# Expert rows packed by halves of 128 in a fused tower of attention and a mixture of experts: 76 tiles in place of 88, on one core

## The chip, the core and the metric

The kernel runs on one core of a Trainium2 chip. The metric is the device time of one launch in microseconds. Five engines work side by side and meet through semaphores: TensorE (PE, and PEld for its weight loads), VectorE (DVE), ScalarE (ACT), GpSimd (POOL) and SyncE (SP), which only starts transfers.

## The reference, cut to what matters

```python
h = tok(x)                                   # 64 sequences of 125 tokens, 128 features
h = h + attention(layernorm(h))              # softplus weights in place of a softmax
t = layernorm(h).reshape(-1, 128)            # 8000 rows
hs = gelu(einsum('td,nfd->ntf', t, sw1) + sb1[:, None, :])      # 2 shared experts, 512 hidden
shared = einsum('ntf,ndf->td', hs, sw2) + sb2.sum(axis=0)
probs = softmax(t @ gate_w.T + gate_b)                          # 8 routed experts
top_v, top_i = top_k(probs, 2)
hr = gelu(einsum('td,efd->etf', t, rw1) + rb1[:, None, :])
oe = einsum('etf,edf->etd', hr, rw2) + rb2[:, None, :]
routed = einsum('etd,te->td', oe, cw)        # cw: top_v at the two chosen experts, else 0
h = h + shared + routed
```

So each of the 8000 rows goes through both shared experts and through two of the eight routed ones: 16,000 routed rows, which are sorted by expert.

## The kernel before, in words

**Layout.** The 64 sequences are 16 groups of 4 (`GROUP`), and the groups are three parts of 5, 6 and 5 (`PART_GROUPS`, L31). Every part has its own slots in DRAM (`x_slots`, `y_slots`, L66 and L67): expert after expert, each expert's rows rounded up to whole tiles of 256 (`TILE`). `PART_TILES` (L35, L36) is the number of tiles that a part needs at worst, made even: 28, 32 and 28, so 88 tiles, or 44 pairs. All of them are computed, filled or not.

**Attention stage.** The `pipeline` calls of each engine run the groups through projection, normalization, rotation, scores, softplus, weighted sum and the second normalization. On DVE this list also holds the routing of parts 0 and 1 (`routing`, L1223): `route_centre`, `route_first_choice`, `route_second_choice`, `route_ranks`, `route_slots` and `tile_table`. They are chains of small DVE instructions, each of which waits for the one before (`link_r`, L1128). `route_ranks` (L1174) counts each expert's rows and tiles, `route_slots` (L1188) turns ranks into slot numbers `pos`, and `tile_table` (L1207) writes the expert of each tile into `tile_ex`. For part 1 ranks and slots stand behind the pipeline, before `shift2(NG - 1)` (L1239 to L1244).

**Pairs.** Then a sequence of pairs runs (`segments`, L309): 10 shared pairs, 44 routed pairs, 22 shared pairs. A unit is one half of a pair: a shared unit takes 250 rows through one of the two shared experts, a routed unit takes one tile of 256 rows. A pair is numbered p and its two units 2p and 2p+1. For each unit PE multiplies up into `pre_ps` (`unit_up`, L697: 12 matmuls of 256 columns, high and low parts of float16 in three products), ACT applies gelu with the bias of the expert into `gel` (`gelu`, L926: four instructions), DVE splits the result into an upper half (`split_high`, L1250) and a lower half (`split_low`, L1257), and PE multiplies down (`unit_down`, L709: 24 matmuls). Routed tiles are loaded into `xr_in` by SP, turned by PE (`transpose_tile`, L724) and stored by ACT into `xr_t` (`xr_out`, L943). DVE adds the bias of the expert in `tile_output` (L1269), and SP stores the tile. `pe_step`, `act_step` and `dve_step` give each engine's order, written out by hand: in step p, PE does down of pair p, up of the second unit of pair p+1 and of the first unit of pair p+2; DVE splits the units of pair p+1. `gel`, `hhi`, `hlo` and `pre_ps` have two buffers each, taken in turn.

**Between the first pairs** stand the last group's steps and the routing of part 2: on DVE (L1318 to L1335) `x_split(NG - 1)` and `tile_table(1)` before pair step 0, then `route_centre` before step 2, `route_first_choice` before step 3, `route_second_choice` before step 4, `route_ranks` before 5, `route_slots` before 6, `tile_table` before 7 and `gates` before 8. On ACT the last second normalization, `x_norm(NG - 1)`, stands between steps -1 and 0 (L970), and `router_exp`, which loads tables twice, before step 6 (L976).

**POOL** starts one indirect DMA for each sequence and choice: 128 scatters of rows into `x_slots` (L499), then 128 gathers of results from `y_slots` (L508), in order. A part's scatters wait for its `pos`; SP's tile loads of a part wait for all its scatters (L423). The gathers of part h wait until its last pair is stored (L540), and from the ninth group on for the sums of the group eight before. DVE sums them into `h_all` (`combine`, L1276): four groups in 16 of the routed pairs, one quarter in each, beginning at `starts_early` (L1295, pair 36), and two quarters in each of the last 22 pairs; what is left comes behind the last pair, and SP stores group by group.

## Time and profile before

| what | us |
|---|---|
| median of 3 runs | 685.07 (682.99 to 688.38) |
| the profiled execution | 684.17 |
| its span, first to last instruction | 682.3 |
| what lies around the span | 1.9 |
| mean granted clock of TensorE | 0.979 of full speed |

The span is what the profile's rows cover; the execution's own time is 1.9 us more, and lies 0.9 us below the median of the runs. All rows below are from this one execution.

### The profile page before, as it was taken

What the parts mean: (1) busy time and instruction counts of PE and PEld (TensorE: products, weight loads), DVE (VectorE), ACT (ScalarE), POOL (GpSimd) and SP (SyncE); (2) the same over time, 40 slices, a digit from 0 to 9 for tenths busy, and PEclk for the clock granted to TensorE, in tenths of its full rate; (3) what the DMA queues carried; (4) which work ended last, traced back from release to release, by engine and by line L of the source; (5) the groups of instructions that cost most, each with busy time, mean ns of one, the idle gap of its engine ahead of it and who ended that gap; (6) DMA issues with size and microseconds to landing.
All of it is one profiled execution on the core that took longest, in us unless ns stands there. A gap on an engine that the chain in (4) does not pass through costs nothing.

```text
span 682.3 us, 20161 instructions
## 1 busy us (share of the span) xinstructions
PE 644.6 (94%) x7198; PEld 561.8 (82%) x7198; DVE 573.6 (84%) x1122; ACT 526.8 (77%) x1055; POOL 445.7 (65%) x349
## 2 busy tenths in 40 slices
PE   6889999899997889999999999999999999999994
PEld 5566767676765779899999999999999989999994
DVE  1468999898697679888888888889999989999996
ACT  1867877556654868988888888888888888888882
POOL 2422121126766668886888885888888888888881
PEclk9979999899998889999999999999999999999998
DMA  9767466232211111134444444444444342222222
GB/s 336 251 175 253 139 219 197 77 95 67 77 26 25 30 48 37 44 95 124 126 129 131 129 131 113 127 125 129 129 127 128 100 110 73 51 66 52 65 51 58
DMA packets 101485, 76.15 MB, mean 112 GB/s; under 512 B 20935, under 2 KB 96651, under 8 KB 101134
## 3 DMA queue, kind: packets, MB, share of 16 engines
q1 hardware_dynamic: 79680, 57.15, 27.8%
q0 software_dynamic: 20544, 16.68, 9.9%
q8 instruction: 62, 1.02, 0.6%
q10 hardware_dynamic: 1166, 1.03, 0.5%
q14 instruction: 33, 0.27, 0.1%
HBM read 39.19 MB, written 35.36 MB: 109 GB/s over the span
## 4 chain that ended last, share of the span: by engine, by line
PE 71%; DVE 18%; ACT 4%; issue 3%; DMA 2%; ACTq 1%; DVEq 0%; POOL 0%
PE y_ps L717 10%; PE y_ps L718 9%; PE y_ps L719 9%; PE pre_ps L704 9%; PE pre_ps L703 9%; PE pre_ps L705 9%; DVE flow L1071 4%; PE y_ps L566 4%; PE xp_ps L733 3%; DVE st L1034 2%; DMA flow<-in_rowb 2%; PE pre_ps L639 2%; PE xp_ps L631 2%; ACT flow L932 2%; DVE flow L1262 2%
## 5 line engine op out<-in xcount | busy, mean ns | idle before, releaser
L932 ACT ACTIVATE flow<-pre_ps,b,down 128x256 f32<-128x256 f32 (+1 forms) x608 | 292.6, 562 | 30.3 <-PE pre_ps L705 11.2
L508 POOL DMA_INDIRECT rows_all<-y_slots,pos x128 | 207.2, 1618 | 42.3 <-issue 38.4
L499 POOL DMA_INDIRECT x_slots<-rows_all,pos x128 | 189.6, 1481 | 54.1 <-issue 42.7
L717 PE MATMUL y_ps<-whi,flow 128*128 (+1 forms) x1216 | 217.2, 222 | 6.4 <-DVE flow L1262 6.3
L718 PE MATMUL y_ps<-wlo,flow 128*128 (+1 forms) x1216 | 215.5, 221 | 0.0
L719 PE MATMUL y_ps<-whi,flow 128*128 (+1 forms) x1216 | 215.5, 221 | 0.0
L1262 DVE SCALAR_TENSOR_TENSOR flow<-flow,up 128x1024 f16<-128x1024 f32 (+1 forms) x152 | 192.4, 1265 | 0.4
L1255 DVE TENSOR_SCALAR flow<-flow,up 128x1024 f16<-128x1024 f32 (+1 forms) x152 | 124.0, 816 | 44.3 <-ACT flow L932 31.8
L717 PEld LDWEIGHTS y_ps<-whi,flow 128*128 128x128 f16 (+1 forms) x1216 | 140.0, 115 | 12.8 <-DVE flow L1262 7.8
L718 PEld LDWEIGHTS y_ps<-wlo,flow 128*128 128x128 f16 (+1 forms) x1216 | 140.2, 115 | 1.0
L719 PEld LDWEIGHTS y_ps<-whi,flow 128*128 128x128 f16 (+1 forms) x1216 | 140.3, 115 | 0.0
L703 PE MATMUL pre_ps<-xr_t,whi 128*128 128x256 f16 x352 | 95.9, 273 | 0.0
L704 PE MATMUL pre_ps<-xr_t,whi 128*128 128x256 f16 x352 | 95.9, 273 | 0.0
L705 PE MATMUL pre_ps<-xr_t,wlo 128*128 128x256 f16 x352 | 95.9, 273 | 0.0
L703 PE MATMUL pre_ps<-xt_all,whi 128*128 128x250 f16 x256 | 69.7, 272 | 0.0
L704 PE MATMUL pre_ps<-xt_all,whi 128*128 128x250 f16 x256 | 69.7, 272 | 0.0
L705 PE MATMUL pre_ps<-xt_all,wlo 128*128 128x250 f16 x256 | 69.5, 271 | 0.0
L946 ACT ACTIVATE xr_t<-xp_ps 128x512 f16<-128x512 f16 x88 | 52.5, 597 | 17.3 <-PE xp_ps L733 16.8
L485 POOL TENSOR_TENSOR ve<-mv,epsc 125x4 f32<-125x4 f32 x16 | 3.2, 201 | 91.5 <-DVE mv L1041 91.3
L831 ACT ACTIVATE flow<-h_all,sh,rs 125x128 f32<-125x128 f32 x64 | 26.3, 482 | 37.3 <-DVE sh L1061 37.3
L1071 DVE SCALAR_TENSOR_TENSOR flow<-pre_ps,colb,rope 128x500 f32<-128x500 f32 x64 | 45.0, 723 | 1.0 <-PE pre_ps L601 0.6
L1034 DVE BATCH_NORM_STATS2 st<-h_all 125x6 f32<-125x128 f32 x128 | 27.9, 280 | 19.9 <-ACT h_all L850 18.3
(177 smaller groups left out, 1115.1 us busy)
## 6 DMA issues: line engine op xcount, KB each, us to landing
x_slots<-zeros SPq DMA_DIRECT2D x44, 256.0 KB, 4.7
xr_in<-x_slots SPq DMA_DIRECT2D x88, 128.0 KB
y_slots<-flow SPq DMA_DIRECT2D x88, 128.0 KB
flow<-in_x SPq DMA_DIRECT2D x8, 750.0 KB, 5.2
h_all<-in_x SPq DMA_DIRECT2D x12, 375.0 KB, 5.0
out<-h_all SPq DMA_DIRECT2D x16, 250.0 KB
rows_all<-in_rw SPq DMA_DIRECT2D x1, 2048.0 KB, 13.2
x_slots<-rows_all,pos POOLq DMA_INDIRECT x128, 3.2
```

What stands on the lines that cost most here:

```text
L499: nc.gpsimd.indirect_dma_start(x_slots[h], bass.IndirectOffsetOnAxis(ap=pos[0:T, b, k:k + 1], axis=0), rows_all[0:T, b, :], None).then_inc ...
L508: nc.gpsimd.indirect_dma_start(gat[0:T, g % GBUF, b, k, :], None, y_slots[h], bass.IndirectOffsetOnAxis(ap=pos[0:T, g * GROUP + b, k:k + 1 ...
L703: nc.tensor.matmul(dst, hi, x_hi, start=True, stop=False)
L704: nc.tensor.matmul(dst, hi, x_lo, start=False, stop=False)
L705: last = nc.tensor.matmul(dst, lo, x_hi, start=False, stop=True)
L717: nc.tensor.matmul(dsts[t], h, hi, start=first and f == 0, stop=False)
L718: nc.tensor.matmul(dsts[t], h, lo, start=False, stop=False)
L719: last = nc.tensor.matmul(dsts[t], l, hi, start=False, stop=final and f == FC - 1 and (first or t == 1))
L932: last = nc.scalar.activation(gel[:, par, f * TILE:f * TILE + n], pre_ps[:, par, f // 2, (f % 2) * TILE:(f % 2) * TILE + n], ACT.Gelu, bia ...
L1071: nc.vector.scalar_tensor_tensor(rparts[:, n].rearrange("p (b t) -> p b t", t=T), src[:, 0:GT].rearrange("p (b t) -> p b t", t=T), colb[:, ...
L1255: nc.vector.tensor_scalar(high, g, up[:, 1:2], None, ALU.mult).then_inc(s_hhi, 1)
L1262: nc.vector.scalar_tensor_tensor(low, g, up[:, 1:2], high, ALU.mult, ALU.subtract).then_inc(s_hlo, 1)
```

## The change

Sizes, and the numbers that steer the tile table. `PART_TILES` becomes 24, 28 and 24: 76 tiles, 38 routed pairs. `MAXT` becomes 24 in place of 12.

```diff
-PART_TILES = [(n * T * TOP + E * (TILE - 1)) // TILE for n in PART_B]
-PART_TILES = [n + n % 2 for n in PART_TILES]
+PART_HALVES = [(n * T * TOP + E * (P - 1)) // P for n in PART_B]
+PART_TILES = [-(-n // (2 * SUB)) * 2 for n in PART_HALVES]
+MIXED = E // SUB
...
-MAXT = -(-MAXB * T // TILE)
+MAXT = -(-MAXB * T // P // SUB) * SUB
```

An expert's rows are now rounded up to halves of 128. An expert with an odd number of halves puts its first half into one of four mixed tiles (`MIXED`) at the start of the part's slots, two experts to a tile; its other halves fill whole tiles. The mixed tiles are the first units of the part's first four pairs.

```diff
+        def is_mixed(n, par):
+            return par == 0 and any(first <= n < first + MIXED for first in PART_PAIR[:PARTS])
...
             def slot_rows(slots, n, par):
                 h = sum(n >= k for k in PART_PAIR[1:PARTS])
-                return slots[h][bass.ds(((n - PART_PAIR[h]) * 2 + par) * TILE, TILE), :].rearrange("(s p) n -> p s n", p=P)
+                local = n - PART_PAIR[h]
+                tile = local + par * MIXED if local < MIXED else local * 2 + par
+                return slots[h][bass.ds(tile * TILE, TILE), :].rearrange("(s p) n -> p s n", p=P)
```

A mixed tile is multiplied by two experts' weights, half by half: up in 24 matmuls of 128 columns, gelu in 8 instructions, the output in two. (`cols` and `e` hold two experts there, one elsewhere; the addresses of both are made ahead.)

```diff
                 for f in range(FC):
-                    dst = pre_ps[:, par, f // 2, (f % 2) * TILE:(f % 2) * TILE + n]
...
+                    for t, col in enumerate(cols):
+                        dst = pre_ps[:, par, f // 2, (f % 2) * TILE + t * m:(f % 2) * TILE + (t + 1) * m]
+                        xh, xl = x_hi[:, t * m:(t + 1) * m], x_lo[:, t * m:(t + 1) * m]
+                        hi, lo = part(0, 0, col, f), part(1, 0, col, f)
...
+                    for t, col in enumerate(cols):
+                        last = nc.scalar.activation(gel[:, par, f * TILE + t * m:f * TILE + (t + 1) * m],
...
+                if len(e) == SUB:
+                    for t in range(SUB):
+                        last = nc.vector.scalar_tensor_tensor(
+                            y_out[:, par, t:t + 1], y[:, t:t + 1], yscale[:, 0:1], b2[:, bass.ds(e[t], 1), :], ALU.mult, ALU.add)
```

The routing chains grow, in all three parts:

```diff
-                link_r(nc.vector.tensor_reduce(te[0:T, 1], full, X, ALU.add))
+                link_r(nc.vector.tensor_reduce(te[0:T, 0], full, X, ALU.add))
+                link_r(nc.vector.tensor_reduce(te[0:T, 1], full.rearrange("p e (n k) -> p e n k", k=SUB)[:, :, :, 1], X, ALU.add))
...
-                link_r(nc.vector.tensor_tensor_scan(te[0:T, 2], keep[h][0:T, 0, 0:E], te[0:T, 1], 0.0, ALU.mult, ALU.add))
-                link_r(nc.vector.tensor_tensor(te[0:T, 3], te[0:T, 2], te[0:T, 1], ALU.subtract))
-                link_r(nc.vector.scalar_tensor_tensor(A, over_b(te[0:T, 3], nb), float(TILE), A, ALU.mult, ALU.add))
...
+                link_r(nc.vector.scalar_tensor_tensor(odd, pairs, -float(SUB), halves, ALU.mult, ALU.add))
+                link_r(nc.vector.tensor_tensor_scan(odd_sum, ones, odd, 0.0, ALU.mult, ALU.add))
+                link_r(nc.vector.tensor_tensor_scan(pair_sum, ones, pairs, 0.0, ALU.mult, ALU.add))
+                link_r(nc.vector.tensor_scalar(filled, singles_const[0:T, 0:E:SUB], odd_sum[:, E - 1:E], None, ALU.is_lt))
+                link_r(nc.vector.tensor_reduce(singles, filled, X, ALU.add))
+                link_r(nc.vector.scalar_tensor_tensor(first, pair_sum, singles, pairs, ALU.add, ALU.subtract))
+                link_r(nc.vector.scalar_tensor_tensor(shift, pairs, -float(SUB), odd_sum, ALU.mult, ALU.add))
+                link_r(nc.vector.tensor_tensor(shift, shift, odd, ALU.subtract))
+                link_r(nc.vector.scalar_tensor_tensor(shift, first, -float(SUB), shift, ALU.mult, ALU.add))
+                link_r(nc.vector.scalar_tensor_tensor(C, over_b(pairs, nb), float(TILE), A, ALU.mult, ALU.is_le))
+                link_r(nc.vector.scalar_tensor_tensor(A, over_b(first, nb), float(TILE), A, ALU.mult, ALU.add))
+                link_r(nc.vector.scalar_tensor_tensor(C, over_b(shift, nb), float(P), C, ALU.mult, ALU.mult))
+                link_r(nc.vector.tensor_tensor(A, A, C, ALU.add))
```

`tile_table` had 5 instructions and has 14: the end of each expert's whole tiles, a compare and a count for the tiles, the same for the eight single halves, three more for validity and for the second expert, one that adds the first, and five copies.

The upper half of gelu is taken by a form with two tensor inputs until pair step `starts_early` (now 30), and as before from there on:

```diff
-                nc.vector.tensor_scalar(high, g, up[:, 1:2], None, ALU.mult).then_inc(s_hhi, 1)
+                if alone:
+                    last = nc.vector.tensor_scalar(high, g, up[:, 1:2], None, ALU.mult)
+                else:
+                    factor = up[:, 1:2].rearrange("p (f n) -> p f n", f=1).to_broadcast([P, g.shape[1], n])
+                    last = nc.vector.tensor_tensor(high, g, factor, ALU.mult)
+                last.then_inc(s_hhi, 1)
...
-                        split_high(p * 2 + 2 + par, par, 2 * T if shared else TILE, shared)
+                        split_high(p * 2 + 2 + par, par, 2 * T if shared else TILE, shared, p >= starts_early)
```

The last group's second normalization and its followers move by one pair, on DVE (below), on ACT (`x_norm` before step 1, `x_t_out` before 2, `logits_out` before 3) and on PE (`t2` before 2, `lg` before 3):

```diff
             units(dve_step, -2, 0)
+            tile_table(1)
+            units(dve_step, 0, 1)
             x_split(NG - 1)
-            tile_table(1)
-            units(dve_step, 0, 2)
+            units(dve_step, 1, 3)
             route_centre(PARTS - 1)
-            units(dve_step, 2, 3)
+            units(dve_step, 3, 4)
             route_first_choice(PARTS - 1)
-            units(dve_step, 3, 4)
             route_second_choice(PARTS - 1)
             units(dve_step, 4, 5)
```

## Rows read from the trace of the kernel before

**Rows 1.** the page, busy time and share of the span of each engine

```profile
PE 644.6 (94%) x7198; PEld 561.8 (82%) x7198; DVE 573.6 (84%) x1122; ACT 526.8 (77%) x1055; POOL 445.7 (65%) x349
```

**Rows 2.** windows: length, busy us (instructions) of each engine, clock, DMA share, GB/s

```profile
230.60:293.80 63.20, 57.98 (x724) 52.42 (x722) 54.48 (x88) 52.85 (x109) 50.45 (x34) 0.97 0.17 44
340.00:360.00 20.00, 20.00 (x282) 19.05 (x279) 17.28 (x21) 17.63 (x36) 16.65 (x12) 1.00 0.46 126
```

**Rows 3.** instructions grouped by line with shapes apart; busy us, mean ns, idle before

```profile
L932 ACT ACTIVATE flow<-pre_ps,b,down 128x256 f32<-128x256 f32 x352 | 170.2, 564 | 13.5 <-PE pre_ps L705 1.1
...
L831 ACT ACTIVATE flow<-h_all,sh,rs 125x128 f32<-125x128 f32 x64 | 26.3, 482 | 37.3 <-DVE sh L1061 37.3
...
L1255 DVE TENSOR_SCALAR flow<-flow,up 128x750 f16<-128x750 f32 x64 | 47.7, 746 | 14.7 <-PE y_ps L719 11.5 <-ACT flow L932 3.0
...
L1091 DVE TENSOR_TENSOR flow<-flow 128x500 f32<-128x500 f32 x16 | 11.1, 693 | 0.6
...
L1287 DVE SCALAR_TENSOR_TENSOR h_all<-rows_all,gatev,h_all 125x128 f32<-125x128 f32 x128 | 38.2, 342 | 0.0
```

**Rows 4.** timeline of POOL, then DVE, 395 to 402 us; start, duration, engine

```profile
395.77 1.23 POOL L499 DMA_INDIRECT x_slots<-rows_all,pos  x1 [0.30 <-issue]
397.31 1.62 POOL L499 DMA_INDIRECT x_slots<-rows_all,pos  x1 [0.30 <-issue]
399.23 1.99 POOL L499 DMA_INDIRECT x_slots<-rows_all,pos  x1 [0.30 <-issue]
...
395.88 0.47 DVE L1272 SCALAR_TENSOR_TENSOR flow<-y_ps,yscale,b 128x256 f32<-128x256 f32 x1
396.27 1.27 DVE L1262 SCALAR_TENSOR_TENSOR flow<-flow,up 128x1024 f16<-128x1024 f32 x1
397.82 0.75 DVE L1255 TENSOR_SCALAR flow<-flow,up 128x1024 f16<-128x1024 f32 x1 [0.28 <-ACT flow L932]
398.49 0.48 DVE L1272 SCALAR_TENSOR_TENSOR flow<-y_ps,yscale,b 128x256 f32<-128x256 f32 x1
...
401.63 0.47 DVE L1272 SCALAR_TENSOR_TENSOR flow<-y_ps,yscale,b 128x256 f32<-128x256 f32 x1
```

**Rows 5.** timeline of ACT in the same stretch, and PE starting a unit's down

```profile
395.79 1.94 ACT L932 ACTIVATE flow<-pre_ps,b,down 128x256 f32<-128x256 f32 x4
397.92 0.60 ACT L946 ACTIVATE xr_t<-xp_ps 128x512 f16<-128x512 f16 x1 [0.20 <-PE xp_ps L733]
...
398.96 0.22 PE L717 MATMUL y_ps<-whi,flow 128*128 x1
```

**Rows 6.** timeline of DVE, part 0: slots and tile table among attention work

```profile
148.18 0.17 DVE L1191 TENSOR_TENSOR te<-te 125x8 f32<-125x8 f32 x1
148.38 0.32 DVE L1192 SCALAR_TENSOR_TENSOR work<-te,work 125x160 f32<-125x160 f32 x1
...
150.01 0.68 DVE L1096 SCALAR_TENSOR_TENSOR flow<-xp_ps,flow 125x500 f32<-125x500 f32 x1
...
161.73 0.68 DVE L1096 SCALAR_TENSOR_TENSOR flow<-xp_ps,flow 125x500 f32<-125x500 f32 x1 [0.74 <-ACT flow L825]
```

**Rows 7.** timeline of DVE: longer waits in the first pairs, first routed output

```profile
236.81 0.52 DVE L1109 CAST rows_all<-flow 125x512 f16<-125x512 f32 x1 [2.24 <-ACT flow L839]
...
251.67 0.33 DVE L1151 TENSOR_TENSOR logits_and_second<-logits_and_second,gateb 125x160 f32<-125x160 f32 x1 [1.70 <-ACT logits_and_second L870]
...
280.25 0.74 DVE L1255 TENSOR_SCALAR flow<-flow,up 128x750 f16<-128x750 f32 x1 [1.33 <-ACT flow L932]
...
300.87 0.47 DVE L1272 SCALAR_TENSOR_TENSOR flow<-y_ps,yscale,b 128x256 f32<-128x256 f32 x1
```

**Rows 8.** timeline of POOL (a scatter, the last gather), then the last DVE work

```profile
230.22 1.25 POOL L499 DMA_INDIRECT x_slots<-rows_all,pos  x1 [0.23 <-issue]
...
666.71 1.19 POOL L508 DMA_INDIRECT rows_all<-y_slots,pos  x1 [0.30 <-issue]
...
674.60 2.70 DVE L1287 SCALAR_TENSOR_TENSOR h_all<-rows_all,gatev,h_all 125x128 f32<-125x128 f32 x10
```

More of the change, by code:

```diff
@@ L954, in act_step @@
                 if "routed" in (kind1, kind2):
-                    experts = experts_of(mybir.EngineType.Activation, n1 - 1 if kind1 == "routed" else n2 - 2, 2, 4)
+                    experts = experts_of(mybir.EngineType.Activation, n1 - 1 if kind1 == "routed" else n2 - 2, 3, 6)
                 for par in range(2):
@@ L1191, in route_slots @@
-                link_r(nc.vector.tensor_tensor(te[0:T, 3], te[0:T, 2], te[0:T, 1], ALU.subtract))
-                link_r(nc.vector.scalar_tensor_tensor(A, over_b(te[0:T, 3], nb), float(TILE), A, ALU.mult, ALU.add))
+                halves, pairs, odd, odd_sum, pair_sum, first, shift = (te[0:T, n] for n in range(7))
+                filled, singles = te[0:T, 7, 0:MIXED], te[0:T, 7, MIXED:MIXED + 1]
+                ones = keep[h][0:T, 0, 0:E]
+                link_r(nc.vector.scalar_tensor_tensor(odd, pairs, -float(SUB), halves, ALU.mult, ALU.add))
@@ L1207, in tile_table @@
             def tile_table(h):
                 tiles, t0 = PART_TILES[h], sum(PART_TILES[:h])
[L1209 to L1212 removed]
+                pairs, odd_sum, first, end = (te[0:1, n] for n in (1, 3, 5, 8))
@@ new lines, in tile_table @@
+                by_single, valid = (single_ex[:, n] for n in range(2))
+                ids = singles_const[0:1]
+                link_r(nc.vector.tensor_tensor(end, first, pairs, ALU.add))
+                passed_by(end[:, 0:E - 1], tile_ids[0:1, 0:tiles], tile_exf[:, 0:tiles])
+                passed_by(odd_sum[:, 0:E - 1], ids, by_single)
+                link_r(nc.vector.tensor_scalar(valid, ids, odd_sum[:, E - 1:E], None, ALU.is_lt))
+                link_r(nc.vector.tensor_tensor(by_single, by_single, valid, ALU.mult))
@@ L1215, in tile_table @@
                     row += t0 // 2
-                    last = nc.vector.tensor_copy(tile_ex[:, row:row + tiles // 2, lo:hi], by_pair[:, :, k:k + hi - lo])
-                    if lo < 3:
+                    link_r(nc.vector.tensor_copy(tile_ex[:, row:row + tiles // 2, lo:hi], by_pair[:, :, k:k + hi - lo]))
+                for column, row in ((0, 2), (5, 0)):
+                    row += t0 // 2
+                    last = nc.vector.tensor_copy(tile_ex[:, row:row + MIXED, column], second_exf[:])
+                    if column == 0:
```

138 lines of the change are left out of this document (81 added, 57 removed).

## The prediction, as put on record before the change was run

> **What bounds the kernel now.** The busy shares come first: PE is busy for 94% of the span, DVE for 84%, ACT for 77% and POOL for 65% [rows 1]. That is a mean over stages, so the windows are next. Of the two in [rows 2] the second lies in the routed pairs: PE has no idle time there (20.00 of 20.00 us) at the full clock, while DVE has 17.3 and ACT 17.6. PE is the bound, and a routed pair costs what PE needs: DVE's outputs for the same half of two pairs in a row start at 395.88 and 401.63, so 5.75 us [rows 4]. The first window covers DVE's work of pair steps -1 to 8. PE is busy for 58.0 of 63.2 us and DVE for 54.5, and neither is full: they wait for each other, and DVE's routing chains lie between. In the attention stage DVE sits on the cycle of each group: behind part 0's slots its next work starts with no wait (150.01), behind the tile table it waits 0.74 us for ACT [rows 6].
>
> POOL is the engine that an average hides. From 230.22 until 667.90 it starts 97 scatters and 128 gathers almost without a pause; the last gather ends 14.4 us before the span does, and the last sums start at 674.60 [rows 8]. If PE gets faster, this chain is next. How fast it runs depends on DVE: a scatter beside only DVE's output and lower half takes 1.23 us (395.77), one beside the upper half at 397.82 takes 1.62, and one that meets the upper half too takes 1.99 (399.23) [rows 4]. Three starts to a pair, 5.75 / 3 = 1.92 us each.
>
> **The tiles.** 44 routed pairs become 38. Each pair removed was bound by PE, so 6 x 5.75 = 34.5 us go. The shared pairs stay, and so does the tail behind the last one.
>
> **Routing chains.** A small link costs 0.20 us from start to start and one of 160 elements 0.35 (0.32 and the gap) [rows 6]. `route_slots` has nine small links for two and four wide ones for one: 7 x 0.20 + 3 x 0.35 = 2.45 us, 2.6 with part 1's 192 elements. `route_ranks` compares and counts twice as many elements and counts once more: 0.5. `tile_table` has nine more links: 9 x 0.20 - 0.1 = 1.7. For part 0 slots and ranks cost all of their 2.95, as nothing waits behind them now, and the table 1.7 - 0.74 = 0.95: 3.9 us together. The ends are 2 (another engine sets some of the cycle) and 4.7. Part 1's ranks I take at nothing, since DVE waits for the last group's products there, or 0.5 without that cover; its slots stand right ahead of the first split, 2.6 in full.
>
> **The first pairs.** Between 230.6 and 293.8 DVE gains table(1), ranks, slots and table of part 2, 1.7 + 0.5 + 2.45 + 1.7 = 6.35, and the new upper halves of 20 shared units. For their price I use the two-input row of 500 elements, 0.69 us [rows 3], and 0.32 for 160 [rows 6], a slope of 1.1 ns: 0.97 for 750 elements in place of 0.75, so 20 x 0.22 = 4.4. Together 10.75. DVE has 8.7 us of idle time there to take some of it [rows 2]. Of its three long waits the third, 1.33 us for ACT's table loads, is filled by the longer slots. The first two, 2.24 for the last norm and 1.70 for its logits [rows 7], come from ACT doing a gelu and more before it gets there, while DVE has one unit less work. The move by a pair keeps that order, so I expect both again, one pair later, some 3.5 us; the move itself I take at nothing, between -2.2 (a wait gone) and +1 (a new one). DVE then needs 54.5 + 10.75 + 3.5 = 68.7 in place of 63.2: 5.5 us more. If all other idle time goes it is 2, if all stays 10.75. With the slots of part 1: 8.1.
>
> **Two-input form in the routed pairs.** 42 routed units get it. At 1024 elements the slope gives 0.69 + 524 x 1.1 ns = 1.27, and the lower half, which has two inputs and 1024 elements, takes 1.27 [rows 4]. The next instruction starts 0.08 before the end (397.82 and 0.75, then 398.49). A unit on DVE is then 1.19 + 0.40 + 1.27 = 2.86 us against PE's 2.875. It just fits, and I take it at nothing. At the other end, 0.1 us over for each unit makes 4 us.
>
> The Trainium skill (VectorE: DVE Perf Modes, the section on the TRN2 errata) gives (N+151)/0.96 ns for such an fp32 instruction, an estimate of 1.22 us at 1024; by that a unit would have 0.06 us to spare rather than 0.015, and the sum would be the same.
>
> **Mixed tiles.** Twelve units, the first of four pairs in each part. On ACT eight gelus of 128 columns stand for four of 256. Four of 256 take 1.94 and one 0.56, so they start 0.46 apart [rows 3, 5]; the 128-wide activation is 0.08 shorter, so 7 x 0.38 + 0.48 = 3.14, which is 1.2 more. ACT is busy for 17.63 / 20 x 5.75 = 5.07 us of a pair, with this 6.27, or 0.52 over PE's pair, 2.1 after four of them. PE starts a unit's down at 398.96, 1.42 us after its lower half is ready (396.27 + 1.27 = 397.54) [rows 4, 5], so that much lag is free; the new form takes 0.5 of it in parts 0 and 1. That leaves about 1 us for each part, 3 us in all. The dear end is no gain from narrower gelus: 7 x 0.46 + 0.56 = 3.78, 1.16 over for each pair, 3.7 a part, 11 us. The cheap end is all under cover, 0. The second output instruction (0.34 for 128 elements [rows 3]) and PE's 24 narrow matmuls for 12 wide ones over the same columns are smaller than ACT's excess and beside it; PE's extra addresses are made by its sequencer, whose cost no row shows: 0, or up to 0.3 a unit, 4 us, if it is late.
>
> The Trainium skill (ScalarE: Activation LUTs, What ACT_TABLE_LOAD costs) speaks against splitting the gelus: it gives a fixed 280 ns and 93 more for a second pointer operand, less 93 of overlap, so an estimate of 0.39 for each start at 128 columns; the sum would grow by at most 1 us.
>
> **POOL after the change.** Until pair step 30 DVE no longer takes the one-input form, so an operation should cost 1.23 to 1.25 plus a 0.30 gap, 1.53 for 1.92. The chain comes to the same scatter 6 us later, at 236. Now 437.7 - 225 x 1.92 = 6 us of it are pauses; I take 10, and 97 x 1.53: scatters end near 394. The first routed output is at 300.87 [rows 7]; pair step 30 is 20 pairs behind it, with the 12 us from above and 2 of mixed tiles near 430, so some 20 gathers fit before it. The other 108 at 1.92 take 207 us, so the last ends near 637, and DVE needs it some 14 us before the end, near 649. I take no cost. Part 2's first tiles are needed 26 pairs after the first ones, near 456, long after all scatters.
>
> **Sum.** 684.2 (the profiled execution: span 682.3 and 1.9 around it) - 34.5 + 3.9 + 8.1 + 3.0 = 664.7. That execution is 0.9 us below the median of 685.07; I forecast 665.
>
> **Rivals.**
> (a) POOL becomes the bound and the kernel gets slower. If scatters and gathers keep 1.92 us whatever form DVE uses, the chain starts 6 us later and ends at 674, and the tail of 14.4 makes a span of 688, 690 in all, for all that PE saves. It decides from a mean of (649 - 236) / 225 = 1.84 us for each of the 225 starts, pauses included; now it is 437.7 / 225 = 1.95, and I expect (637 - 236) / 225 = 1.78. For it: how full POOL is. Against it: the 1.23 beside a two-input lower half. With half of the speed-up the chain ends near 660 and the time is 675.
> (b) DVE or ACT becomes the bound in the routed pairs: 0.1 us a unit over (4) and the dear end of the mixed tiles (11 rather than 3), 664.7 + 4 + 8 = 677.
> (c) The additions are hidden: 2 for part 0, 2 + 2.6 at the first pairs, nothing for mixed tiles: 684.2 - 34.5 + 6.6 = 656.
> (d) The change doesn't save six pairs, as PE waits elsewhere for tiles or results: the gain is halved, 682.
>
> **How the numbers follow.** Forecast (660 to 670) 0.52, (a) 0.04 in full and 0.06 by half, (b) 0.15, (c) 0.19, (d) 0.04. Leaving out the tails gives 655 to 677 for 8 in 10. A measurement of this kernel tells about 1% from no change: faster by over 1% (under 678) 0.92, within it 0.04, slower 0.04.
>
> **What would show it.** Routed pairs still 5.75 us apart and 38 of them; DVE's upper half at 1.2 to 1.27 us until the sums, then 0.75 to 1.0; scatters at 1.2 throughout; ACT waiting for nothing in the mixed pairs and PE idle near them for 1 us a part; the first routed output 12 us later than 300.87; the last gather well ahead of the last sums. I am wrong if POOL's last gather ends beside the last sums, if PE idles in plain routed pairs, or if the first routed output comes less than 8 or more than 16 us later.

## The result, and the profile after

The kernel is slower: 703.98 us (698.88 to 704.66) against 684.36 (682.99 to 688.38), a ratio of 1.0266, interval 1.0224 to 1.0308. The profiled execution took 704.66 us, its span is 702.8. I had forecast 665, within 655 to 677. Of all launches behind the numbers below one is left out: one of the four of e13 took 2132 us, and no trace of it was kept.

The page of after, busy time and share of each engine:

```profile
PE 626.1 (89%) x6862; PEld 535.1 (76%) x6862; DVE 577.3 (82%) x1158; ACT 508.8 (72%) x1043; POOL 416.2 (59%) x349
```

Beside [rows 1] PE has 18.5 us less busy time and the span has grown by 20.5. No other engine has filled up; ACT and POOL have less to do than before. So the first question is what PE waits for. The windows (length, busy us of each engine, clock, DMA share, GB/s), the first two those of [rows 2]:

```profile
230.60:293.80 63.20, 53.21 (x601) 47.26 (x599) 56.17 (x115) 45.37 (x93) 47.80 (x35) 0.90 0.16 39
340.00:360.00 20.00, 19.10 (x266) 17.60 (x267) 17.31 (x20) 15.53 (x31) 16.04 (x14) 1.00 0.45 123
```

In routed pairs PE was busy for 20.00 of 20.00 us and is now for 19.10. The view of waits (total us, times, longest) shows where; the kernel before has no "issue" row for the routed downs but one of 0.2 us:

```profile
PEld y_ps L739 <- issue: 32.5, 36, 2.8
...
PE y_ps L739 <- issue: 16.0, 26, 2.6
```

"Issue" means that nothing in the records held the engine: no semaphore, no DMA. L739 is the first matmul of a down. In a pair's first down it stands behind the load of the pair's experts into registers and a block of address operations, which PE's sequencer (the part that reads the program and feeds the engine) carries out. The timeline of PE shows one such wait at the head of most pairs, here first in pairs with a mixed tile, then in plain ones:

```profile
324.23 0.22 PE L739 MATMUL y_ps<-whi,flow 128*128 x1 [2.64 <-issue]
...
333.05 0.22 PE L739 MATMUL y_ps<-whi,flow 128*128 x1 [1.24 <-issue]
339.98 0.22 PE L739 MATMUL y_ps<-whi,flow 128*128 x1 [1.02 <-issue]
...
364.83 0.22 PE L739 MATMUL y_ps<-whi,flow 128*128 x1 [0.32 <-issue]
370.96 0.22 PE L739 MATMUL y_ps<-whi,flow 128*128 x1 [0.23 <-issue]
377.25 0.22 PE L739 MATMUL y_ps<-whi,flow 128*128 x1 [0.38 <-issue]
```

And DVE had long done its part. Its timeline in the first mixed pair and in a plain one, the counterpart of [rows 4] and of the last row of [rows 7]:

```profile
318.33 0.60 DVE L1338 SCALAR_TENSOR_TENSOR flow<-y_ps,yscale,b 128x128 f32<-128x128 f32 x2
318.85 1.28 DVE L1325 SCALAR_TENSOR_TENSOR flow<-flow,up 128x1024 f16<-128x1024 f32 x1
...
321.80 1.28 DVE L1325 SCALAR_TENSOR_TENSOR flow<-flow,up 128x1024 f16<-128x1024 f32 x1
326.47 1.23 DVE L1317 TENSOR_TENSOR flow<-flow,up 128x1024 f16<-128x1024 f32 x1 [3.40 <-PE y_ps L741]
327.61 0.60 DVE L1338 SCALAR_TENSOR_TENSOR flow<-y_ps,yscale,b 128x128 f32<-128x128 f32 x2
...
364.35 0.48 DVE L1341 SCALAR_TENSOR_TENSOR flow<-y_ps,yscale,b 128x256 f32<-128x256 f32 x1
366.37 1.22 DVE L1317 TENSOR_TENSOR flow<-flow,up 128x1024 f16<-128x1024 f32 x1 [0.35 <-PE y_ps L741]
367.51 0.48 DVE L1341 SCALAR_TENSOR_TENSOR flow<-y_ps,yscale,b 128x256 f32<-128x256 f32 x1
...
370.57 0.48 DVE L1341 SCALAR_TENSOR_TENSOR flow<-y_ps,yscale,b 128x256 f32<-128x256 f32 x1
```

From 318.33 to 327.61 is one pair, 9.28 us. From 364.35 to 370.57 is a plain one, 6.22. A pair took 5.75 before. The down that PE began at 324.23 reads the lower half of 318.85, which ended at 320.13; even that of 321.80, for the pair's second unit, was done at 323.08.

The stretch from the first routed output (before 300.87, after 318.33) to the first shared output behind the routed units (555.79 and 575.84) took 254.9 us for 44 pairs and takes 257.5 for 38. I call it the routed stretch below: six pairs fewer, and no time saved. The rest of the 20 us comes ahead of it. The windows of this stretch, before and after:

```profile
300.87:555.79 254.92, 254.79 (x3539) 242.31 (x3537) 225.11 (x302) 223.46 (x444) 206.48 (x129) 1.00 0.46 124
318.33:575.84 257.51, 232.72 (x3178) 214.85 (x3176) 210.31 (x278) 202.69 (x424) 188.73 (x135) 0.97 0.42 111
```

At the old pace the work of 38 pairs would keep PE busy for 254.79 x 38 / 44 = 220.0 us. It is busy for 232.7 and idle for 24.8. So of the 37.5 us above 220.0 a third is not idle time: the same matmuls take 12.7 us longer, and the granted clock is 0.97 in place of 1.00. Of the idle time 16.0 us are the "issue" waits above. Another 8.2, in four mixed pairs, are put down to DVE's lower half, as here:

```profile
386.30 1.28 DVE L1325 SCALAR_TENSOR_TENSOR flow<-flow,up 128x1024 f16<-128x1024 f32 x1
...
390.97 0.22 PE L739 MATMUL y_ps<-whi,flow 128*128 x1 [1.80 <-DVE flow L1325]
```

But the half that this down reads is that of 386.30, done at 387.58. The one named ended at 390.65 and belongs to the pair's second unit. It is the same in the other three. So these waits are PE's own as well.

What I had priced on the other engines came out near its price. By line and shape (busy, mean ns, idle before), against [rows 3], and the timeline of POOL, against [rows 4] and [rows 8]:

```profile
L1317 DVE TENSOR_TENSOR flow<-flow,up 128x1024 f16<-128x1024 f32 x42 | 51.5, 1225 | 25.8 <-PE y_ps L741 19.4 <-ACT flow L958 5.5
L958 ACT ACTIVATE flow<-pre_ps,b,down 128x128 f32<-128x128 f32 x96 | 34.9, 469 | 2.1 <-PE pre_ps L727 2.1
L1317 DVE TENSOR_TENSOR flow<-flow,up 128x750 f16<-128x750 f32 x20 | 18.7, 935 | 0.9 <-ACT flow L958 0.8
```

```profile
368.94 1.28 POOL L518 DMA_INDIRECT x_slots<-rows_all,pos  x1 [0.30 <-issue]
370.53 1.18 POOL L518 DMA_INDIRECT x_slots<-rows_all,pos  x1 [0.30 <-issue]
...
659.61 2.30 POOL L527 DMA_INDIRECT rows_all<-y_slots,pos  x1 [0.30 <-issue]
```

Two inputs cost 0.935 us at 750 elements (I had 0.97) and 1.225 at 1024 (1.27). In the routed pairs, from 320 to 400 us, scatters average 1.27 us beside 1.60 before; I had 1.23 to 1.25 throughout, but from 240 to 300 they still average 1.46 (1.53 before). The last gather ends at 661.9, 41 us ahead of the end of the span, so POOL is not the bound.

### The profile page after: what moved, and what is told of

The parts are those of the page before. It is cut to its first block, busy times and chain, and to the rows that moved or that the text cites. A ratio compares the mean times of both kernels' runs of the same rounds, so it can differ in the third digit from the quotient of the medians.

```text
span 702.8 us, 19381 instructions
## 1 busy us (share of the span) xinstructions
PE 626.1 (89%) x6862; PEld 535.1 (76%) x6862; DVE 577.3 (82%) x1158; ACT 508.8 (72%) x1043; POOL 416.2 (59%) x349
## 4 chain that ended last, share of the span: by engine, by line
PE 63%; DVE 20%; issue 7%; ACT 5%; DMA 2%; ACTq 1%; DVEq 1%; POOL 0%
PE y_ps L739 10%; PE y_ps L741 8%; PE y_ps L740 8%; PE pre_ps L725 7%; PE pre_ps L726 7%; PE pre_ps L727 7%; DVE flow L1097 4%; PE y_ps L585 3%; PE xp_ps L755 2%; DMA flow<-in_rowb 2%; DVE st L1060 2%; DVE flow L1325 2%; ACT flow L958 2%; PE pre_ps L658 2%; PE xp_ps L650 2%
## 5 line engine op out<-in xcount | busy, mean ns | idle before, releaser
L958 ACT ACTIVATE flow<-pre_ps,b,down 128x256 f32<-128x256 f32 (+2 forms) x608 | 281.3, 547 | 39.2 <-PE pre_ps L727 19.5
L739 PE MATMUL y_ps<-whi,flow 128*128 (+1 forms) x1120 | 204.5, 225 | 37.2 <-DVE flow L1325 19.6
L518 POOL DMA_INDIRECT x_slots<-rows_all,pos x128 | 172.5, 1348 | 56.5 <-issue 42.4
L741 PE MATMUL y_ps<-whi,flow 128*128 (+1 forms) x1120 | 203.4, 224 | 0.0
L740 PE MATMUL y_ps<-wlo,flow 128*128 (+1 forms) x1120 | 203.2, 223 | 0.0
L1325 DVE SCALAR_TENSOR_TENSOR flow<-flow,up 128x1024 f16<-128x1024 f32 (+1 forms) x140 | 177.2, 1266 | 0.4
L739 PEld LDWEIGHTS y_ps<-whi,flow 128*128 128x128 f16 (+1 forms) x1120 | 132.5, 118 | 50.5 <-issue 32.5
L741 PEld LDWEIGHTS y_ps<-whi,flow 128*128 128x128 f16 (+1 forms) x1120 | 132.9, 119 | 0.0
L1317 DVE TENSOR_TENSOR flow<-flow,up 128x1024 f16<-128x1024 f32 (+1 forms) x62 | 70.2, 1132 | 26.7 <-PE y_ps L741 19.4
L1314 DVE TENSOR_SCALAR flow<-flow,up 128x750 f16<-128x750 f32 (+1 forms) x78 | 60.3, 773 | 33.7 <-PE y_ps L741 21.5
L725 PE MATMUL pre_ps<-xr_t,whi 128*128 128x256 f16 (+1 forms) x352 | 88.0, 262 | 0.0
L726 PE MATMUL pre_ps<-xr_t,whi 128*128 128x256 f16 (+1 forms) x352 | 87.7, 261 | 0.0
L727 PE MATMUL pre_ps<-xr_t,wlo 128*128 128x256 f16 (+1 forms) x352 | 87.5, 261 | 0.0
```

The source lines that it names most:

```text
L518: nc.gpsimd.indirect_dma_start(x_slots[h], bass.IndirectOffsetOnAxis(ap=pos[0:T, b, k:k + 1], axis=0), rows_all[0:T, b, :], None).then_inc ...
L725: nc.tensor.matmul(dst, hi, xh, start=True, stop=False)
L726: nc.tensor.matmul(dst, hi, xl, start=False, stop=False)
L727: last = nc.tensor.matmul(dst, lo, xh, start=False, stop=True)
L739: nc.tensor.matmul(dsts[t], h, hi, start=first and f == 0, stop=False)
L740: nc.tensor.matmul(dsts[t], h, lo, start=False, stop=False)
```

## The experiments

Besides whole times I read two stretches from the profiles. A is the time from the first split (230.60 before, 238.02 after) to the first routed output. B is the routed stretch. Both are steadier than a whole time, because the start of any of these kernels scatters: the first group's `h_all` comes between 61.1 and 66.7 us whatever the edit, and all that follows moves with it.

| run | us | ratio to before (interval) | A | B |
|---|---|---|---|---|
| before | 684.4 | | 70.3 | 254.9 (44 pairs) |
| after | 704.0 | 1.0266 (1.0224 to 1.0308) | 80.3 | 257.5 (38) |
| e1_rows6 | 701.2 | | 70.6 | 271.1 (44) |
| e2_load6 | 704.1 | | 71.4 | 277.4 (44) |
| e3_pe_single | 684.1 | | 79.0 | 238.5 |
| e4_aligned | 705.4 | | 80.3 | 259.4 |
| e5_lean | 694.9 | 1.0148 (1.0101 to 1.0195) | 80.0 | 248.3 |
| e6_before_lean | 685.7 | 1.0017 (0.9991 to 1.0044) | 71.5 | 254.8 (44) |
| e7_rows8 | 683.0 | | 79.0 | 237.1 |
| e8_lean_rows8 | 681.1 | 0.9953 (0.9927 to 0.9979) | 79.0 | 235.1 |
| e9_narrow_one | 674.5 | 0.9847 (0.9811 to 0.9882) | 78.6 | 229.7 |
| e10_wide_addr | 674.1 | 0.9849 (0.9790 to 0.9907) | 78.2 | 227.5 |
| e11_one_input | 677.9 | 0.9909 (0.9879 to 0.9939) | 77.6 | 235.3 |
| e12_norm_as_before | 683.5 | 0.9988 (0.9967 to 1.0009) | 81.5 | 234.7 |
| e13_ahead | 675.7 | 0.9874 (0.9826 to 0.9922) | 77.3 | 228.8 |
| e14_before_ahead | 684.9 | 0.9997 (0.9975 to 1.0018) | 70.7 | 254.8 (44) |
| e15_before_links | 692.9 | 1.0118 (1.0074 to 1.0161) | 78.0 | 254.8 (44) |

Times are medians, A and B come from the one execution that was traced. Runs without an interval ran once. Before took 685.8 beside e1 to e4, and in the median 684.3 beside e5 to e8, 684.6 beside e9 to e12, 685.7 beside e13 to e15; the ratios are to these. B scatters by little: before, e6, e14 and e15 all have 254.8 or 254.9. A scatters more: it lies between 70.3 and 71.5 in the five kernels with the old chains and no links added (before, e1, e2, e6, e14), so a difference of less than about a microsecond says nothing.

**e1 and e2: the row of the expert table alone.** The change makes a row of `tile_ex` six numbers instead of four, and a plain pair loads columns 1 to 4. e1 puts that row into the kernel before:

```
-        tile_ex = sb("tile_ex", [1, NTILES // 2 + 2, 4], I32)
+        tile_ex = sb("tile_ex", [1, NTILES // 2 + 2, 6], I32)
...
-                tile_ex[0:1, bass.ds(n + 2, 1), lo:hi].rearrange("p n k -> p (n k)"), engines=[engine],
+                tile_ex[0:1, bass.ds(n + 2, 1), lo + 1:hi + 1].rearrange("p n k -> p (n k)"), engines=[engine],
```

> The kernel before with rows of six numbers in the tile table and its four experts in columns 1 to 4, so that a load starts 4 bytes into a row of 24 in place of at a row of 16. Nothing else changes. Theory A (the load of experts takes longer when it does not lie on its old boundary, and TensorE's sequencer, which does it at the head of every routed pair, is then late): plain routed pairs at 6.0 to 6.1 us in place of 5.75, TensorE idle 0.3 us at the head of each pair, time 684 + 44 x 0.3 = 697. Theory B (the plain pairs of the changed kernel are slower by VectorE's two-input form or by what the mixed pairs leave behind): pairs stay at 5.75, time 684.

In e2 PE also loads all six numbers:

```
+            if engine == mybir.EngineType.PE:
+                _, values = nc.values_load_multi_w_load_instructions(
+                    tile_ex[0:1, bass.ds(n + 2, 1), 0:6].rearrange("p n k -> p (n k)"), engines=[engine],
...
+                return values[1:5]
```

> As the run before it, and TensorE loads all six numbers of a row in each pair and uses the middle four; no more addresses are computed. Theory A (a load costs by where it lies and how long it is): the gap at the head of a pair grows beyond that of the four-number load, to 0.6 us or more, pairs at 6.3 or more, time 710. Theory C (the mixed pairs are slow by their doubled addresses and matmuls, 14 more register operations on either side, not by the load): as in the run with four numbers, within 3 us.

The layout alone costs the kernel before 16 us, all of it in B: 271.1 - 254.9 = 16.2, 0.37 a pair. The view of waits of e1 shows the row that before lacks:

```profile
PEld y_ps L717 <- issue: 19.8, 42, 0.8
PE y_ps L717 <- issue: 7.9, 30, 0.5
```

The same number of instructions, the same matmuls, four numbers loaded: the only difference is where they lie. The edit moves the numbers that the other engines load too, but the idle time is PE's, at the first matmul behind its own load. Theory A holds, with somewhat more than it asked for (pairs of 6.16 us on average). Two more numbers, for PE alone (e2), add 6.3 us to B, 0.14 a pair; as such a load also begins 4 bytes earlier, this is not the price of the length alone. The pairs are the 6.3 us of theory A, the total (704.1) is short of its 710.

**e3: one expert for a mixed tile, on PE only.** It leaves out the second expert's products; ACT and DVE do their mixed work as in after.

```
-                              [e * F for e in down_experts(n, par, experts)], True, True)
+                              [e * F for e in down_experts(n, par, experts)[:1]], True, True)
```
(and so in the up and in the three calls of `addresses`)

> The changed kernel with TensorE taking a mixed tile as a whole one: the first expert's weights alone, 12 wide matmuls up, one set of addresses. ScalarE's eight gelus, VectorE's two outputs and the six-number loads stay. It leaves out the second expert's products of the mixed tiles. Theory C (addresses and narrow matmuls make TensorE late): most of the 25 to 30 us that the mixed pairs lose come back, time 675 to 683. Theory D (ScalarE's eight gelus or the longer load make them slow): less than 8 us come back, time 697 or more.

B falls from 257.5 to 238.5, with pairs near a mixed tile mostly at 6.1 to 6.9 us; the total, 684.1, is 1.1 above the range of theory C. So ACT's eight gelus and DVE's second output, which stay, are not what makes a mixed pair 7.4 to 9.3 us (the last of each part 6.8 or 6.9); PE's own part is.

**e4: the plain load back on 16 bytes** (rows of 12 numbers, every column moved by 3).

```
-                tile_ex[0:1, bass.ds(n + 2, 1), first:last].rearrange("p n k -> p (n k)"), engines=[engine],
+                tile_ex[0:1, bass.ds(n + 2, 1), first + 3:last + 3].rearrange("p n k -> p (n k)"), engines=[engine],
```

> The changed kernel with rows of 12 numbers in the tile table, all columns moved by three, so that the four-number loads of plain pairs start on a multiple of 16 bytes again; the six-number loads stay off it. Theory A: the plain routed pairs go from 6.1 back to 5.75 us, 26 x 0.3 = 8 us less, time 696. Theory B: no change, 704.

Plain pairs fall back to 5.7 to 5.9. But the load of a mixed pair now begins 12 bytes into its row, and these pairs mostly take 7.9 to 10.2 us; B ends where it was. So where a mixed pair's load begins matters as well, and more than in a plain pair.

**e5 and e6: addresses that nobody uses.** Ahead of each up, `addresses(0, ...)` makes eight slice addresses, but the up uses these slices as the stationary operand, with another start, and makes its own eight between its matmuls. e5 takes the calls out of after, e6 out of before:

```
-                        if kind1 == "routed":
-                            addresses(0, up_experts(n1, 1, experts))
                         up_step(p * 2 + 3, kind1, n1, 1, experts)
```

> The kernel after without the two calls of addresses(0, ...) ahead of the ups: an up computes its eight (mixed: sixteen) slice addresses in registers a second time anyway, so 16 of the 56 register operations of a routed pair go, and of a mixed one 24 of 84; every matmul stays. Theory S (TensorE's sequencer is the late part wherever a pair is over 5.75 us, and it pays for register operations): routed pairs fall towards 5.8 us, first routed output to first shared output 235 to 245 us instead of 257.5, the whole kernel 682 to 692. Theory L (the sequencer is held by the load of the experts alone, not by operations): 257 us stays, within 3. Theory N (the narrow matmuls of mixed tiles cost it on the engine itself): plain pairs may fall, mixed ones stay at 8 to 9 us, total 695 to 700.

> The kernel before with the same two calls left out. There the sequencer had no idle time ahead of a down, so by theories S, L and N all alike the time stays within 1 per cent of before (routed pairs 5.75 us). If it falls by more than 1 per cent, the sequencer was already a bound before the change, and the 5.75 us of a routed pair was not a price of the matmuls.

B falls by 9 in after, to 248.3, between the ranges of theory S (235 to 245) and theory L (254 or more); plain pairs take about 6.0 us and mixed ones still 7.1 to 8.5. It falls by nothing in before. PE's sequencer has room in a routed pair of before for what is wasted on it, and none once the load is late. The 9 are not all the sequencer's own time: the granted clock over B went from 0.97 to 0.99 with them.

**e7 and e8: rows of eight numbers.** Columns 1 to 4 stand first, the second experts behind them, so every load of PE begins on 32 bytes; e8 has e5's edit too.

```
+            place = {1: 0, 2: 1, 3: 2, 4: 3, 0: 4, 5: 5}
+            places = [place[c] for c in range(lo, hi) if wide or 0 < c < 5]
+            first, last = min(places), max(places) + 1
```

> The kernel after with rows of eight numbers: the four that a plain pair needs stand in columns 0 to 3, the second experts in 4 and 5, so that each load begins on 32 bytes. Computes the same. Theory A (a load that does not begin on its boundary is what is late in plain pairs, and the same in mixed ones): plain pairs 5.8 us, and mixed ones, whose load was off by 8 or 12 bytes in the runs before, 7 to 8 instead of 8 to 9; total about 690. Theory S alone: plain pairs 5.8, mixed ones as they were (8 to 9), total 696 to 700.

> Both edits together: rows of eight numbers and no addresses ahead of the ups. Theory S with A: nearly all of the lost time comes back, routed pairs 5.75 with mixed ones under 6.7, first routed output to first shared output 222 to 228 us, total 670 to 675, faster than both kernels. Theory N: mixed ones 7 to 8 us, total 683 to 690.

This is the largest single cause: B falls from 257.5 to 237.1 with the same instructions. Plain pairs are 5.75 again and mixed ones 6.8 to 7.5 instead of 7.4 to 9.3. The window of e7's routed stretch:

```profile
316.98:554.10 237.12, 222.75 (x3178) 211.01 (x3176) 211.16 (x277) 202.67 (x424) 188.78 (x131) 1.00 0.45 120
```

Beside after, PE idles 10.4 us less and is busy 10.0 us less for the same matmuls, at a granted clock of 1.00 in place of 0.97. How much of the 10.0 is the clock and how much are matmuls that waited for the sequencer one by one isn't separated; in e1 PE is busy 6.9 us longer than in before with the clock at 1.00 in both. The window 318.3 to 346, after and then e8, shows where the clock fell, beside a PE with more idle time:

```profile
318.30:346.00 27.70, 22.69 (x308) 20.85 (x305) 20.50 (x27) 20.16 (x45) 20.33 (x16) 0.94 0.39 103
```

```profile
318.30:346.00 27.70, 26.13 (x374) 24.59 (x372) 25.34 (x30) 23.15 (x48) 20.30 (x15) 1.00 0.44 118
```

With the load in place the wasted operations are worth 2 us (235.1), not the 9 of e5. My theory expected nearly all of the loss back from e8, and that is not so: mixed pairs keep 1.25 us over a plain one, and 681.1 in all lies between the 670 to 675 of one theory and the 683 to 690 of the other. PE's timeline of e8 in two of them:

```profile
377.87 0.22 PE L741 MATMUL y_ps<-whi,flow 128*128 x1 [1.09 <-issue]
377.92 0.22 PE L742 MATMUL y_ps<-wlo,flow 128*128 x1
377.98 0.22 PE L743 MATMUL y_ps<-whi,flow 128*128 x1
...
385.08 0.22 PE L741 MATMUL y_ps<-whi,flow 128*128 x1 [1.28 <-issue]
```

The excess is this wait. All of PE's waits in B of e8 are of this kind, 12.1 us in 12 places, and none is for ACT or DVE. So ACT's eight gelus, the whole of my price for a mixed tile, cost nothing here.

**e9 and e10: more matmuls, or more addresses?** Both start from e8 and both leave out the second expert's share of the up product. e9 keeps 24 narrow matmuls but makes one expert's addresses; e10 takes 12 wide matmuls and makes the second expert's addresses unused, in a block behind them. The call of e9 and that of e10:

```
+                            [e * F for e in up_experts(n, par, experts)[:1]], 1 + is_mixed(n, par))
...
+                            [e * F for e in up_experts(n, par, experts)[:1]])
+                    for e in up_experts(n, par, experts)[1:]:
+                        for f in range(FC):
+                            for w in range(2):
+                                pe.lower_ap(part(w, 0, e * F, f))
```

> The kernel of e8_lean_rows8 with one edit in the ups of the twelve mixed tiles: the 24 matmuls stay narrow (128 columns), but both halves take the slices of the first expert, whose eight addresses are computed once (leaves out the second expert's share of the up product). Register operations 1760 to 1640, matmuls as they were. Theory M (what is left of a mixed pair's excess, 7.0 against 5.75 us, is the number of narrow matmuls: with 24 in the up as in the down, TensorE's sequencer no longer gains on the engine during an up): mixed pairs stay at 6.8 to 7.1 us. Theory R (register operations): they fall to 6.2 to 6.5.

> The kernel of e8_lean_rows8 with the other half of the same edit: the ups of mixed tiles take 12 matmuls of 256 columns with the first expert's slices, and the second expert's eight addresses are computed but not used (leaves out the second expert's share of the up product). Register operations stay 1760, matmuls 144 fewer. Theory M: mixed pairs 5.8 to 6.2 us, routed stretch 222 to 226 us instead of 235. Theory R: they stay at 6.6 to 7.0.

Both fell between my two theories, with mixed pairs mostly at 6.0 to 7.0 and 5.8 to 6.9 us: B is 229.7 and 227.5, so 5.4 and 7.6 of the 15 us that were left. What the two have in common is neither the number of matmuls nor the number of operations, but that ten operations fewer stand between the matmuls of a mixed up. That made a new theory, which e13 tests. Between e9 and e10, 144 matmuls less and ten operations more in each of twelve ups are worth 2.2 us.

The Trainium skill (TensorE: Matmul & The Clock Gate, Wait — 56ns, not 53.3ns?) says that matmuls of 128 columns start 55.6 ns apart at the full clock. The starts at 377.87, 377.92 and 377.98 above agree, 0.055 apart on average. The 256-column matmuls of the same timeline start 0.11 apart. So a narrow matmul leaves half the time of a wide one for what the sequencer has to do beside it.

**e13 and e14: the same addresses, made ahead.** One argument makes the block ahead of the up give the addresses that the up uses; the number of operations is that of e8. e13 is e11 (below) with the calls of `addresses` ahead of the ups back in and with this argument; e14 is the kernel before with the argument.

```
-                            pe.lower_ap(part(w, k, e * F, f))
+                            pe.lower_ap(part(w, k, e * F, f), for_matmul_weights=k == 0)
```

> The kernel of e11_one_input, but the eight (mixed: sixteen) slice addresses of each up are computed in one block ahead of it, as those of each down are, instead of one by one between its matmuls; the count of register operations stays 1760. e9 and e10 took 10 operations or 12 matmuls out of an up and each gave 5 to 8 us, while e8 took out 24 that stood in a block and gave 2. Theory B (an operation between matmuls, whose result the next matmul needs, costs the sequencer far more than one in a block): mixed pairs 6.0 to 6.4 us instead of 6.9, routed stretch 225 to 229 us, total 667 to 672. Theory C (each operation costs the same wherever it stands): 235 us, total 677 to 679.

> The same edit in the kernel before: the addresses ahead of its ups become the ones that the ups use. There the sequencer is hidden in every routed pair, so both theories give no change beyond 1 per cent, pairs of 5.75 us.

Mixed pairs of 6.7 to 7.9 us become 6.1 to 6.8 (the last pair of each part aside), and B falls from 235.3 to 228.8, as theory B wanted. In that B is one plain pair of 9.18 us. PE idles 2.38 us in it, and this time the trace names another engine:

```profile
442.39 0.61 DVE L1358 SCALAR_TENSOR_TENSOR h_all<-rows_all,gatev,h_all 125x128 f32<-125x128 f32 x2 [3.18 <-DMA rows_all<-y_slots,pos]
442.92 1.28 DVE L1327 SCALAR_TENSOR_TENSOR flow<-flow,up 128x1024 f16<-128x1024 f32 x1
...
444.34 0.22 PE L741 MATMUL y_ps<-whi,flow 128*128 x1 [2.38 <-DVE flow L1327]
```

The first sum of routed results waits 3.18 us for POOL's gathers. The lower half behind it, which the down of 444.34 reads, comes late, and PE waits for that. No other run has this wait. The first sum needs the first eight gathers. In e8 the eighth starts at 424.5 and the sum at 440.24; here it starts at 438.6, as scatters average 1.62 us from 320 to 400 us, where e8 has 1.35. So POOL is next in line when the pairs get faster. The one-input form, which e13 has from e11, brings it nearer: in e11, with slower pairs, scatters average 1.48 us there. With the pair behind it, which is shorter, this adds 2.7 us to B. e13 with the two-input form was not run.

The total, expected at 667 to 672, is 675.7, and its interval overlaps that of e11. So the gain is shown in the pairs and not in the whole time. In before the edit does nothing, as expected.

**e11 and e12: the two-input form and the last norm,** each undone in e8, the norm by the `units(...)` splits that PE, ACT and DVE have in the kernel before.

```
-                if alone:
+                if True:
```

```
-            units(act_step, -1, 1)
+            units(act_step, -1, 0)
             x_norm(NG - 1)
```

> The kernel of e8_lean_rows8 with the upper halves in the one-input form everywhere (TENSOR_SCALAR instead of TENSOR_TENSOR, same numbers). If the two-input form is worth nothing here (my prediction's step), routed stretch and total stay within 0.5 per cent. If the one-input form, which the combine's scatters and gathers on GpSimd overlap with, were late anywhere, scatters go from 1.2 to 1.5 us and the first routed output or part 2's slots come later; total up by over 1 per cent.

> The kernel of e8_lean_rows8 with the last norm, its transposes and its logits at the places where the kernel before has them (one pair earlier). The first routed output comes at 312.4 us in e8 and 300.9 before; part 0's and part 1's longer chains account for 5 to 7 of the 11.5. If the later norm costs the other part: first routed output 307 to 309, total 3 to 5 us less. If the norm's place is worth nothing: within 1.5 us. If the later norm takes waits out that the longer chains would bring: later than 313.

B stays within 0.4 us in both. The one-input form takes 1.4 us off A, not much more than A scatters. With it scatters from 320 to 400 us average 1.48 us in place of 1.35, and over the whole execution 1418 ns beside 1400 in e8; in e11 nothing waits for them. The norm a pair later seems worth having: its old place makes A 2.5 longer, as the third reading wanted, and the ratios are 0.9988 and 0.9953 (their intervals overlap a little).

**e15: the chains' links alone, in the kernel before** (9, 2, 12 and 9 copies).

```
+            def more_links(n, rows):
+                for _ in range(n):
+                    link_r(nc.vector.tensor_copy(te[0:rows, 0], te[0:rows, 1]))
```

> The kernel before with 32 more small links on DVE (copies of one row of te to another, waited for as the others are) where the change adds its own behind the first split: 9 behind part 1's table, 2, 12 and 9 behind part 2's ranks, slots and table, some 6.4 us of DVE. From the first split to the first routed output before takes 70.3 us, and with the change 77.6 (e11, one-input form) to 80.3. My prediction let DVE's 8.7 us of idle time there take some of the chains and all of ACT's table wait: 72 to 73 us. Theory I (each link stands on the critical path there, and idle time takes none): 76 to 77.

The copies took 2.3, 0.4, 3.1 and 2.1 us, 7.9 together by the timeline of DVE, two of its rows here:

```profile
280.40 3.07 DVE L1203 COPY te<-te 125x8 f32<-125x8 f32 x12
...
289.27 2.12 DVE L1203 COPY te<-te 1x8 f32<-1x8 f32 x9
```

A grew by 7.7 us, from 70.3 to 78.0; beside the 71.5 of e6, the longest A with the old chains, it is 6.5. Links added there cost nearly their whole length, and idle time takes little of it. With them the granted clock over A is 0.93 in place of 0.98, so part of the price may be the clock. B did not move.

## Why the prediction was wrong, step by step

**Where the 40 us lie.** The profiled execution took 704.7 us, and the sum was 664.7. The routed stretch should have been 254.9 - 34.5 + 3.0 = 223.4 and was 257.5: 34.1 us. A should have grown by 5.5 and grew by 10.0: 4.5 us. The rest, 1.4, lies ahead of the first split and behind the routed stretch. So the step that failed is the one that let a routed pair cost what the engine PE needs, 5.75 us, and put PE's sequencer at "0, or up to 0.3 a unit, 4 us".

**What bounds the kernel.** "PE is the bound, and a routed pair costs what PE needs" was read from a PE that is busy for 20.00 of 20.00 us. That was right of the engine and said nothing of its sequencer, which ran just ahead of it. e1 shows how near: a load of the same four numbers from another address makes the average pair 0.37 us longer. A full engine row is no proof that what feeds it has room.

**The tiles, -34.5.** Right where the rest lets it be seen: with the load in place plain pairs are 5.75 and there are 38 of them.

**Mixed tiles, +3 (0 to 11).** This step failed. I priced ACT's eight gelus and put PE's addresses at "0, or up to 0.3 a unit, 4 us, if it is late". Thirty-eight pairs at the old pace would have taken 254.9 x 38 / 44 = 220.1, and B is 257.5, so 37.4 us over. Of these the load's place carries 20.4 (e7), the unused addresses 2.0 (e8), and address operations between narrow matmuls 6.5 or more (e11 to e13). The 8.7 left stand in the trace of e13: "issue" waits of 3.6 us in mixed pairs, the 2.4 for the late gather, and PE busy for 222.5 us in place of 220.0. What the "issue" waits still consist of, the number of operations, the narrow matmuls or the longer load, no run separates. ACT's excess, which was my +3, is not among them: in B PE waits for ACT in neither e8 nor e13. These sizes hold in this order of edits: e3 and e5 show that each is dearer while the load is late (19 and 9), and part of the 20.4 goes with the granted clock (e7).

**The load of the experts.** No term of my sum had it. I went through each instruction that the change adds and not through the data layout that it changes under an instruction it keeps: `experts_of` reads the same four numbers in a plain pair. It is the largest term of the case, and e1 shows it in the kernel before, with nothing else changed (16.2 us over 44 pairs).

**Routing chains, +3.9 and +2.6.** From the first `h_all` to the first split takes 167.4 us before and 171.9 after, and 164.8 to 167.3 in the other runs with the old chains, 171.5 to 173.9 in those with the new ones. That is 4 to 9 against 6.5: right within the scatter.

**The first pairs, +5.5.** A grew by 10.0, and the terms are wrong in both directions. The two-input form costs 1.4 (e11), not 4.4. The links cost nearly all of their length (e15), where I let 8.7 us of idle time take a share. They were also under-priced: by DVE's timelines of before and after, the two tables, the ranks and the slots grew by 1.9, 0.5, 2.9 and 1.9 us, 7.1 together and not 6.35. The later norm gains 2.5 (e12), which lay a little outside my bounds (-2.2 to +1). If the links are charged in full, 7.1 + 1.4 - 2.5 = 6.0. Of the 4 us left 1.3 are the late sequencer in mixed units ahead of the first routed output (A falls by 1.3 in e3 and in e7), and the rest is open. The three waits of 2.24, 1.70 and 1.33 became 2.36, 0.93 and none, so my reading of the waits was right in two of three. What I missed is that PE loses time with DVE: over A its granted clock fell from 0.98 to 0.91, and e15, whose only change is the links, has 0.93.

**Two-input form in routed pairs, 0.** Right for this change (e11: B the same). In e13, which has faster pairs and the one-input form throughout, one pair waits for a gather; whether the two-input form would have prevented that was not run.

**POOL, 0.** Right for this change, though some of that is luck: the scatters ended at 405.2 and not near 394, and the slow pairs gave POOL time. The last gather came 25 us later than I had it (637), and still 41 us before the end. Rival (a) falls as the cause. Its mechanism shows in one place: in e13 the first sum waits for POOL.

**The rivals.** The nearest was (d), that PE waits elsewhere, which I gave 0.04 and priced at half of the gain; the loss was far beyond that. It needed a place, and the sequencer was named a few paragraphs above it. My slower case was put on POOL, the engine that the busy shares show, and not on the one whose cost "no row shows". The latter should have had the wide bound.

Of the kernels that compute everything e13 has the lowest time: the change with rows of eight numbers, one-input upper halves, and addresses made ahead of the ups. It is faster than both kernels, 0.9874 (0.9826 to 0.9922) of before, a gain of 1.3 per cent where the prediction had 3. Against e11 (0.9909) its lead is within the scatter.

## What to carry to other kernels

Where slices are chosen at run time, count the register operations and loads of a step against the engine's time as you count its matmuls, and treat an engine that is busy for 100% as saying nothing of its sequencer. Narrower matmuls can take that slack away twice, by their number and by their addresses. When a table that an engine loads from gets longer rows, keep each load on its old boundary, and when a small chain is added to a stage where engines wait for each other in turn, charge nearly its full length. And look at the granted clock and the busy time when PE has become idle: here the same matmuls took 10.0 us longer at 0.97 than at 1.00.

## What was not expected of the hardware

The same load of four numbers into PE's registers costs 0.37 us more a pair when its row is 24 bytes long and it begins 4 bytes in, than from rows of 16 bytes (e1, one execution). Six numbers that begin 12 bytes into a row of 48 make mixed pairs of 7.9 to 10.2 us, and from the start of rows of 32 bytes 6.8 to 7.5 (e4, e7). Which boundary counts isn't settled. Address operations that stand between matmuls delay PE more than as many in a block ahead: B of 235.3 and 228.8 with the same 1760 operations (e11, e13), where 704 operations in blocks were worth 2 us (e7, e8). The two runs differ in nothing but the place where the addresses are made.
